# Four load buffers, paired index loads and later stores in the softmax and table stages of a four-layer graph network

## The diff under test

In the softmax stage everything that is loaded for a chunk gets four buffers instead of two: logits and forward maxima (now one tensor in HBM and one transfer), penalties, edge indices, destination rows and values; the 0/1 matrix has four buffers too. In the table stage the node rows had four buffers already, and the load no longer waits for the statistics of the chunk two before it. In both stages the row-number table is loaded for two chunks in one transfer (`load_place`, in every second round), and its scatter moves to a helper (`place_rows`). In the table stage the turned rows have two buffers, and TensorE and ScalarE do the second half of a chunk one round later. Stores to HBM are issued five rounds behind the loads (before: three in the table stage, two in the softmax stage), and ScalarE copies the softmax stage's sums two rounds behind instead of one.

```diff
-        logit_dram, fmax_dram = dram("logit_dram", [HEADS, nodes]), dram("fmax_dram", [HEADS, nodes])
+        tops_dram = dram("tops_dram", [HEADS, 2, nodes])
...
+        def load_place(sp, s, where):
+            if s.quad % 2 == 0:
+                b = s.quad // 2
+                precompute(sp, placed[b].after(s.quarter))
+                sp.wait_ge(ready.sem, 1)
+                sp.wait_ge(placed[b].sem, placed[b].after(s.quarter))
+                sp.dma_start(where[b][:].rearrange("p (c t) -> p c t", c=2),
+                             place_dram[bass.ds(s.g, 2)].rearrange("c p t -> p c t")).then_inc(place_in[b].sem, 16)
+        def place_rows(pool, s, where, tiles_here):
+            b, at = s.quad // 2, 2 * TILES * (s.quad % 2)
...
+            pool.wait_ge(place_in[b].sem, place_in[b].after(s.quarter + 1))
+            for t in tiles_here:
+                pool.indirect_dma_start(
+                    row_of_dram, bass.IndirectOffsetOnAxis(where[b][:, at + t:at + t + 1], 0),
+                    where[b][:, at + TILES + t:at + TILES + t + 1], None, bounds_check=nodes - 1, oob_is_err=False,
+                ).then_inc(placed[b].sem, 16)
...
 # table stage: node_pre
+                turned = [xt, sb("xt_more", [P, XD], own=own)]
...
-                        sp.wait_ge(pre_step.sem, pre_step.after((s.g - 1) * pre_steps))
                         sp.wait_ge(scale_step.sem, scale_step.after((s.g - 3) * scale_steps))
...
-                    pipeline(sp, chunks, [(load, 0), (load_place, 1), (store, 3)])
+                    pipeline(sp, chunks, [(load, 0), (lambda s: load_place(sp, s, where), 0), (store, 5)])
...
-                    pipeline(pe, chunks, [(front, 0), (back, 0)])
+                    pipeline(pe, chunks, [(front, 0), (back, 1)])
...
-                        act.wait_ge(sc_mm.sem, sc_mm.after(s.g))
-                        act.activation(xt[:, :], flat[:, TURN:TURN + XD], ACT.Copy).then_inc(xt_sb.sem, 1)
+                        act.wait_ge(sc_mm.sem, sc_mm.after(s.g - 1))
+                        act.activation(turned[s.slot][:, :], flat[:, TURN:TURN + XD], ACT.Copy).then_inc(xt_sb.sem, 1)
...
-                    pipeline(act, chunks, [(front, 0), (back, 0)])
+                    pipeline(act, chunks, [(front, 0), (back, 1)])
...
 # softmax stage: edge_softmax
+                tops, pen = ([sb(f"{n}_{k}", shape, own=own) for k in range(4)]
+                             for n, shape in (("tops", [HEADS, 2, CHUNK]), ("pen_back", [HEADS, CHUNK])))
+                cols, to_row = ([sb(f"{n}_{k}", shape, I32, own=own) for k in range(4)]
+                                for n, shape in (("cols_back", [P, 2 * TILES]), ("row_back", [P, TILES, P])))
+                matrix, values = ([sb(f"{n}_{k}", shape, own=own) for k in range(4)]
+                                  for n, shape in (("matrix", [P, TILES, P]), ("values", [P, TILES, D])))
...
-                        sp.wait_ge(pre_step.sem, pre_step.after((s.g - 1) * 3))
...
-                        sp.wait_ge(mid_step.sem, mid_step.after((s.g - 1) * 2))
...
+                        sp.wait_ge(pre_step.sem, pre_step.after((s.g - 3) * 3))
+                        sp.wait_ge(mid_step.sem, mid_step.after((s.g - 3) * 2))
+                        sp.dma_start(tops[s.quad][:], tops_dram[:, :, bass.ds(c * CHUNK, CHUNK)]).then_inc(edges.sem, 16)
+                        sp.dma_start(pen[s.quad][:], pen_dram[0, bass.ds(c * CHUNK + 1, CHUNK)].partition_broadcast(HEADS)) \
+                            .then_inc(edges.sem, 16)
+                        sp.dma_start(cols[s.quad][:], inp["edge_idx"][bass.ds(c, 1)].rearrange("o p t -> (o p) t")) \
+                            .then_inc(edges.sem, 16)
+                        sp.dma_start(to_row[s.quad][:].rearrange("p t e -> p (t e)"),
+                                     inp["dst_flat"][0, bass.ds(c * CHUNK, CHUNK)].partition_broadcast(P)).then_inc(edges.sem, 16)
+                        sp.dma_start(values[s.quad][:], values_dram[bass.ds(c * CHUNK, CHUNK), :]
+                                     .rearrange("(t p) c -> p t c", p=P)).then_inc(soft_values[s.quad].sem, 16)
...
-                        (load, 0), (load_place, 1), (lambda s: store_sums(sp, s, chunks - 1 - s.g, 0, res), 2)])
+                        (load, 0), (lambda s: load_place(sp, s, where), 0),
+                        (lambda s: store_sums(sp, s, chunks - 1 - s.g, 0, res), 5)])
...
-                    pipeline(act, chunks, [(exponentials, 0), (copy, 0), (sums, 1)])
+                    pipeline(act, chunks, [(exponentials, 0), (copy, 0), (sums, 2)])
```

More of the change, by code:

```diff
@@ L246, in gnn_kernel @@
                                              slots("hid_in", 16), slots("vec_in", 16))
-        weights_in, placed = slots("weights_in", 64, 0), slots("placed", 32, 0)
+        weights_in, placed = slots("weights_in", 64, 0), slots("placed", 64, 0)
         place_in = slots("place_in", 16)
@@ L252, in gnn_kernel @@
         of_quad = [len(range(k, chunks, 4)) for k in range(4)]
+        of_pair = [len(range(k, chunks // 2, 2)) for k in range(2)]
+        soft_in = [signal(f"soft_in_{k}", 64, 2) for k in range(4)]
+        soft_values = [signal(f"soft_values_{k}", 16, 2) for k in range(4)]
+        pre_quad = [signal(f"pre_quad_{k}", 16, 2) for k in range(4)]
         values_in, values_out = slots("values_in", 16), slots("values_out", 16)
@@ L578, in edge_layer @@
             pre_step.passed(2 * chunks)
+        def load_place(sp, s, where):
[8 more added lines that the diff above has]
+            b, at = s.quad // 2, 2 * TILES * (s.quad % 2)
+            precompute(pool, place_in[b].after(s.quarter + 1))
+            pool.wait_ge(ready.sem, 1)
+            pool.wait_ge(place_in[b].sem, place_in[b].after(s.quarter + 1))
[4 more added lines that the diff above has]
+                ).then_inc(placed[b].sem, 16)
         def join(layer):
@@ L961, in node_pre @@
                 tables = two("tables", [P, 2, TILES, D], own=own)
-                where = two("where", [P, 2 * TILES], I32, own=own)
+                where = two("where", [P, 4 * TILES], I32, own=own)
+                turned = [xt, sb("xt_more", [P, XD], own=own)]
                 normed, squares = two("normed", [P, XD], own=own), two("squares", [P, XD - XS], own=own)
@@ L967, in load @@
                     def load(s):
-                        precompute(sp, scale_step.after((s.g - 3) * scale_steps), pre_step.after((s.g - 1) * pre_steps))
+                        precompute(sp, scale_step.after((s.g - 3) * scale_steps))
                         sp.wait_ge(ready.sem, 1)
-                        sp.wait_ge(pre_step.sem, pre_step.after((s.g - 1) * pre_steps))
                         sp.wait_ge(scale_step.sem, scale_step.after((s.g - 3) * scale_steps))
                         sp.dma_start(xin[s.quad][:], x_rows[0][bass.ds(s.g, 1)].rearrange("o p c -> (o p) c")) \
-                            .then_inc(pre_in[s.slot].sem, 16)
+                            .then_inc(pre_quad[s.quad].sem, 16)
                     def store(s):
@@ L999, in statistics @@
                         st, x = stats[s.quad], xin[s.quad]
-                        dve.wait_ge(pre_in[s.slot].sem, pre_in[s.slot].after(s.half + 1))
+                        dve.wait_ge(pre_quad[s.quad].sem, pre_quad[s.quad].after(s.quarter + 1))
                         dve.wait_ge(scale_step.sem, scale_step.after((s.g - 1) * scale_steps))
@@ L1037, in _ @@
                 def _(pool):
[L1038 to L1046, removed]
                     pipeline(pool, chunks, [
-                        (lambda s: root(pool, s, 32, 2 * TILES, pre_step, pre_steps, root_sb), 0), (place, 1)])
+                        (lambda s: root(pool, s, 32, 2 * TILES, pre_step, pre_steps, root_sb), 0),
+                        (lambda s: place_rows(pool, s, where, (0, 1)), 1)])
                     for k in range(2):
-                        pool.wait_ge(placed[k].sem, placed[k].after(chunks // 2))
+                        pool.wait_ge(placed[k].sem, placed[k].after(of_pair[k]))
                 @block.tensor
@@ L1067, in back @@
                             pe.matmul(psum[:, b, :].rearrange("p (k c) -> p k c", k=2)[:, :, k * P:(k + 1) * P],
-                                      xt[:, k * P:(k + 1) * P], W("sd_s"), start=True, stop=True)
+                                      turned[s.slot][:, k * P:(k + 1) * P], W("sd_s"), start=True, stop=True)
                         for i in range(3):
                             last = pe.matmul(psum[:, b + 1 + i // 2, 256 * (i % 2):256 * (i % 2) + 256],
-                                             xt[:, (2 + i) * P:(3 + i) * P], W("sd_v"), start=True, stop=True)
+                                             turned[s.slot][:, (2 + i) * P:(3 + i) * P], W("sd_v"), start=True, stop=True)
                         last.then_inc(sc_mm.sem, 1)
-                    pipeline(pe, chunks, [(front, 0), (back, 0)])
```

(52 more changed lines are left out.)

## The computation

```python
s, v = _eq_ln(node_input, ...)                       # norm of the node rows
src_s = s @ msrc_ws; src_v = einsum('nud,uk->nkd', v, msrc_wv)      # source table
dst_s = s @ mdst_ws + mdst_bs; dst_v = einsum(..., v, mdst_wv)      # destination table
...
a = einsum('ehk,hk->eh', _smooth_leaky(alpha), alpha_dot)           # logits, 8 heads
amax = segment_max(a, edge_dst, n)
a = exp(a - amax[edge_dst])
a = a / (segment_sum(a, edge_dst, n)[edge_dst] + 1e-12)
ns = segment_sum(vs * a[..., None], edge_dst, n)
nv = segment_sum(vv * a[..., None, None], edge_dst, n)
```

## Where the time went without the edit

| | before |
|---|---|
| median time, us (lowest to highest of 3) | 9517.43 (9490.02 to 9518.84) |
| time of the profiled execution, us | 9532.27 |
| its span, us | 9530.4 |
| busy share: TensorE, VectorE, ScalarE, GpSimd | 73%, 67%, 44%, 54% |
| mean of 16 DMA engines in slices 1 to 4 of 40 (238 us each) | 0.6, 0.6, 0.6, 0.4 |
| the same in slices 11 to 14 | 0.6, 0.6, 0.6, 0.4 |
| granted TensorE clock in slices 11 to 14, share of full | 0.5, 0.5, 0.5, 0.6 |

### Its profile

One profiled execution on the slowest core, in us unless ns is written; L12 is line 12 of the kernel. 1 busy time (PEld: TensorE's weight loads), 2 busy tenths in 40 slices (PEclk: granted clock), 3 DMA queues, 4 the chain that ended last, 5 costly groups with the idle time before them and its releaser, 6 DMA issues. The chain is left out here.

```text
span 9530.4 us, 187507 instructions
## 1 busy us (share of the span) xinstructions
PE 6964.4 (73%) x43168; PEld 6130.4 (64%) x43168; DVE 6341.7 (67%) x22528; ACT 4184.8 (44%) x9729; POOL 5138.3 (54%) x4620
## 2 busy tenths in 40 slices
PE   4656888888333488778799966699955558999655
PEld 2445666666333477777688866588854547999554
DVE  4555777776333488888766667666656666777677
ACT  1333444444111144444444467644445554444344
POOL 3555777776333344444355568755545554444677
PEclk8777877877555699999899988899977779999665
DMA  6664322322666433233254457645444443444455
GB/s 116 138 136 88 78 75 75 78 74 71 117 120 117 91 92 92 91 91 91 84 124 126 124 174 214 186 124 126 124 125 140 139 140 111 120 119 119 135 158 156
DMA packets 1020135, 1119.52 MB, mean 117 GB/s; under 512 B 493014, under 2 KB 681270, under 8 KB 1019664
## 3 DMA queue, kind: packets, MB, share of 16 engines
q1 hardware_dynamic: 837664, 812.91, 32.0%
q0 software_dynamic: 182144, 303.59, 13.2%
HBM read 650.50 MB, written 465.65 MB: 117 GB/s over the span
## 5 line engine op out<-in xcount | busy, mean ns | idle before, releaser
L639 POOL DMA_INDIRECT agg<-seg_rows,edge_idx x1568 | 1538.8, 981 | 892.9 <-issue 609.7
L440 POOL DMA_INDIRECT erow<-e_rows,edge_idx x1176 | 1246.7, 1060 | 1222.2 <-issue 1124.4
L688 POOL TENSOR_TENSOR stats<-stats,power 128x8 f32<-128x8 f32 (+1 forms) x588 | 757.2, 1288 | 1144.6 <-DVE stats L1804 342.0
L389 PE MATMUL banks<-w_all,xt 128*128 128x128 f32 (+1 forms) x2352 | 552.9, 372 | 605.0 <-DVE y_more L915 191.9
L475 PEld LDWEIGHTS banks<-seg,mid 128*128 128x128 f32 x7840 | 929.4, 193 | 15.3
L475 PE MATMUL banks<-seg,mid 128*128 128x128 f32 x7840 | 930.8, 276 | 0.0
L389 PEld LDWEIGHTS banks<-w_all,xt 128*128 128x128 f32 x2352 | 432.9, 249 | 694.4 <-issue 679.9
L523 ACT ACTIVATE mid_t<-banks 128x512 f32<-128x512 f32 x980 | 585.5, 597 | 312.7 <-PE banks L475 309.2
L392 PE MATMUL banks<-w_all,xt 128*128 128x128 f32 x3528 | 650.1, 336 | 0.0
L392 PEld LDWEIGHTS banks<-w_all,xt 128*128 128x128 f32 x3528 | 613.4, 252 | 0.0
L487 PE MATMUL banks<-w_all,mid_t 128*128 128x161 f32 (+1 forms) x2352 | 583.5, 330 | 2.8 <-ACT res L528 2.8
(11 more groups left out here) (261 smaller groups left out, 19847.2 us busy)
## 6 DMA issues: line engine op xcount, KB each, us to landing
dst_row<-in_dst_flat SPq DMA_DIRECT2D x392, 256.0 KB
x_rows<-xo SPq DMA_DIRECT2D x294, 324.0 KB
xin<-x_rows SPq DMA_DIRECT2D x294, 324.0 KB
e_rows<-ets SPq DMA_DIRECT2D x294, 322.0 KB
xin<-in_x SPq DMA_DIRECT2D x196, 324.0 KB
seg_rows<-res SPq DMA_DIRECT2D x196, 322.0 KB
seg_rows<-res SPq DMA_DIRECT2D x98, 384.0 KB
seg_rows<-res SPq DMA_DIRECT2D x98, 338.0 KB
```

The costliest lines, as they stand in the source:

```text
L389: pe.matmul(flat[:, to + k * cols:to + (k + 1) * cols], of[:, k * P:(k + 1) * P], W(w_s), start=True, stop=True)
L440: pool.indirect_dma_start(erow[s.quad][:, t, 0:EROW], None, table, bass.IndirectOffsetOnAxis(idx[s.slot][:, t:t + 1], 0),).then_inc(rows_i ...
L639: pool.indirect_dma_start(agg[s.quad][:, t, 0:SUM_COLS[layer]], None, seg_rows[layer], bass.IndirectOffsetOnAxis(idx[s.slot][:, t:t + 1], ...
L688: pool.tensor_tensor(st[:, at + n:at + 2 * n], st[:, at:at + n], power[:, 0:n], ALU.pow) \
```

## A guess before measuring

The prediction took VectorE's waits for loads as the limit, with DMA transfers as the remaining floor. Savings of 192 us (softmax) and 147 us (table) summed to 339 us off 9517, so 9180 us, range 9040 to 9350 us.

## Timing with the edit

Faster: a run takes 2.6% less time than it did.

| | before | after |
|---|---|---|
| median time, us (lowest to highest of 8) | 9518.14 (9490.02 to 9532.21) | 9271.18 (9251.64 to 9278.82) |
| ratio, 95% interval | | 0.9741 (0.9728 to 0.9754) |
| span of the profiled execution, us | 9530.4 | 9262.6 |
| softmax stage, us a chunk | 811.3/97 = 8.36 | 569.3/97 = 5.87 |
| table stage, us a chunk | 688.6/97 = 7.10 | 681.9/97 = 7.03 |

The kernel is 247 us faster. Of the 267.8 us between the two profiled spans, 242.0 lie between the first and the last chunk of the softmax stage and 6.7 in those of the table stage. Of the other 19 us, some 18 lie in the logits stage between the two (1502.9 us from its first to its last gather before, 1485.3 after), and were not followed up.

What follows compares the result with a forecast made beforehand.

Steps and rivals of the forecast that it cites:

- the softmax term: Softmax stage: deeper loads and later stores cut a chunk from 8.36 to 6.4 us, 98 x 1.96 = 192 us saved.
- the table term: Table stage: loads issued sooner cut a chunk from 7.10 to 5.6 us, 98 x 1.5 = 147 us saved.
- a floor: Softmax and table stages: DMA transfer time, 5.5 and 4.5 us a chunk, which deeper loads can only approach.
- the 86% assumed: Softmax stage: DMA engines busy some 86% of the time, up from 66.0%, giving 6.4 us a chunk.
- The failed step: Table stage: deeper loads shorten VectorE's 2.8 us a chunk of waiting for node rows; 147 us saved.
- a small rest: Table stage: SyncE still waits in order for scattered row numbers, landing in 5.1 us; chunk put at 5.6 us.
- the 5.6 us of the forecast: Table stage: predicted time a chunk after the change, down from 7.10 us.
- The strongest way to no gain: Both stages: transfers allow no more than two thirds busy, sooner loads land later, time stays 9520 us; within 0.3%: chance 0.04.
- The other: Copies on ScalarE: later stores hold them up, giving 9560 us; chance of slower 0.02.

## Looking back

### Why the prediction was right in its range and wrong in one of its two terms

The change made the kernel 2.6% faster, 9518 to 9271 us, inside the forecast range of 9040 to 9350 us but 91 us above the forecast time. The forecast sum had two terms: 192 us from the softmax stage and 147 us from the table stage. They measured 242 us and 7 us. That the time came out inside the range is partly luck: the softmax term was 50 us too small, and some 18 us more came from the logits stage, which the sum did not have, so that the table term, almost wholly missing, was made up for in part.

**The main cause: the softmax stage, loads that SyncE can issue early.** The stage went from 8.36 to 5.87 us a chunk, and VectorE's idle time ahead of its first instruction from 502.6 us (444.2 for loads, 58.4 for TensorE) to 262.4 us, all for loads. SyncE issues in program order. Its waits in front of later loads, 139.7 us for the sums that are to be stored and 100.5 us for a free value buffer, fell to 19.3 and 0.9 us. Two edits do this together. The runs that part them were made on chips on which the kernel before took 73 to 82 us longer than here, and the full change 6.14 us a chunk in this stage. With the stores put back to two rounds behind, and ScalarE's copies of the sums to one, the stage took 8.28 us a chunk, though the four load buffers stayed: SyncE stood 358.5 us ahead of the stores. With the loads alone held back to two chunks, it took 7.23, and SyncE stood 239.1 us for a free value buffer. So behind late stores the depth is worth 1.1 us a chunk, and with deep loads the late stores are worth 2.1. Without the late stores the depth gives little: the whole kernel was then 39 us faster than the kernel before on the same chip. What late stores give without any of the rest was not run. The prediction named both, the depth and SyncE held in front of the next load, and this mechanism was right; only its size was 50 us short.

**The size of that term.** The busy share of the DMA engines was read as a floor: 66.0% of 8.36 us, so 5.5 us a chunk, and 6.4 us at 86%. After the change the share was 84.1%, near the 86% assumed, yet the chunk took 5.87 us: the busy time itself had fallen, from 0.660 x 830 = 548 us to 0.841 x 585 = 492 us for nearly the same bytes (97.38 and 96.63 MB). The higher share is not what shortened it: with the stores put back it was 0.598 x 812 = 486 us. In the table stage, with the wait on SyncE taken away, the engines were busy 0.965 x 545 = 526 us, against 0.662 x 720 = 477 us in the changed kernel on a like chip, for 93 MB in both. What makes the same bytes take more or less busy time stays open; a busy share at one load is no floor to better than about 10% here.

**The failed step: the table stage.** The prediction took VectorE's 2.8 us a chunk of waiting for node rows as a wait that deeper loads would shorten. They could not be issued sooner. SyncE already stood 356.5 us in the kernel before, ahead of the reload of a row-number table, until scattered row numbers had landed. The wait for statistics that the change removes was worth 5.0 us, and the later stores took 67.9 us off the wait at the stores, but after the change SyncE stood 451.3 us for the scatters, 94.8 us more. The prediction did mention this wait, but priced it as a small rest, from a landing of 5.1 us, where the ring counts: node rows, statistics, root (GpSimd's operation on them), scatter, landing (a median of about 8.5 us after the change, an estimate from the starts of scatter and reload), reload, next node rows. One such turn, read from the trace, took 29.8 us for four chunks. The waits became fewer, 47 instead of 73, as the tables of two chunks now come in one load, and longer, up to 13.5 us instead of 8.4. With four buffers for these tables in place of two, and the loops of SyncE and GpSimd unrolled further to address them, SyncE's wait for scatters was gone and the stage fell from 7.44 to 5.59 us a chunk. That is the 5.6 us of the forecast, but by an edit that the change did not have. With four buffers for the stored tables, whose landing ScalarE waits for, it stayed at 7.45.

The Trainium skill, "DMA: Bandwidth & Descriptors", in the section "Anatomy of one DMA — SWDGE (gpsimd) path", says that DMA engines do not wait on semaphores, and that any such wait is taken by the issuing sequencer before dispatch. This case's trace agrees: SyncE stood 451.3 us in front of one kind of reload, the loads behind it in program order unissued, while the transfers kept the DMA engines busy for only 64.9% of the table stretch.

**The rivals.** The strongest way to no gain was that two thirds busy is all these transfers allow. It is refuted: the softmax stage reached 84.1%, and the table stage 96.5% once SyncE no longer waited for scatters. The other was that later stores hold up ScalarE's copies. They did, by 351.0 us in the softmax stage, but VectorE waited only 3.6 us for ScalarE there. Still open is the scatter wait in the softmax stage, 120.0 us before and 117.8 after: what more buffers for its row-number tables would give there was not run.

### What to carry to other kernels

Before more buffers are given to a load, read the waits of the engine that issues it, in program order: a load is as late as the longest wait ahead of it in the queue, whatever its own condition says. If that wait is for something computed from an earlier load, the whole is a ring of latencies, and the buffer in the ring is the one to double. Where the same engine also issues the stores, put them enough rounds behind the loads that their data is ready when their turn comes; here four load buffers without that gave next to nothing.

### What the runs showed of the hardware

Four semaphore increments more at the start of VectorE's program, which nothing waits on, made the kernel 1.35% faster (9354 to 9228 us): in the third layer's node stage, 22 waits of 6.7 us for no visible event, one in nearly every turn of a loop over four chunks, were gone, and the stage fell from 919 to 798 us. The kernel before had 22 such waits too (144.7 us). It can be the place of the loop in VectorE's instructions, or the numbers of the other semaphores, which moved as well; no run tells which. A comparison of two kernels can carry such a difference in a stage that neither touches, so each gain is to be looked up in the stage that it is ascribed to.

The Trainium skill, "Advanced Engine Details and Errata", in the section "ISA Cache", gives the instruction cache as 32 KB (more on TensorE) in only two lines of 256 instructions. A loop that reaches into a third such line could then be fetched again in each turn, depending on where it begins. This is a conjecture: the trace shows 22 waits or none, but where the lines' borders lie, and that it is a fetch, no run here shows.
